# Layer 0 FFN of a four-layer transformer: the product of silu and up of three groups moved from VectorE to GpSimd

### What is the reference?

```python
def _L0_ffn_ref(x, w_gate, w_up, w_down):      # w_gate, w_up: 352 x 128; w_down: 128 x 352
    def fp4_quant_dequant(x):
        xb = x.reshape(shape[:-1] + (shape[-1] // 16, 16))
        scale = jnp.maximum(jnp.max(jnp.abs(xb), axis=-1, keepdims=True) / 6.0, 1e-12)
        idx = jnp.searchsorted(_MID, jnp.abs(xb / scale))
        return (_GRID[idx] * jnp.sign(xb / scale) * scale).reshape(shape)
    def fp4_linear(x, w):
        return jnp.einsum('bsk,nk->bsn', fp4_quant_dequant(x), fp4_quant_dequant(w))
    gate, y = fp4_linear(x, w_gate), fp4_linear(x, w_up)
    h = jax.nn.silu(gate) * y                   # the product that is moved
    return fp4_linear(h, w_down)

h = _layernorm(x) * (1 + cb) + sb
x = x + gb * _L0_ffn_ref(h, ...)                # layer 0; layer 1 begins with _layernorm(x)
```

### Which lines change?

The product of group 0 stays on VectorE. Those of groups 1 to 3 are issued by GpSimd, each after ScalarE's eight halves of that group, the product before it and, from group 2 on, the transposes that read its buffer of `hh`. Between them GpSimd issues the `deviations` of chunks 0 and 1; those of chunks 2 and 3 follow the last product.

```diff
+        def hidden(e, g):
+            flat = lambda a_: a_.rearrange("p t n -> p (t n)")
+            e.wait_ge(silu, 2 * (g + 1) * G)
+            if g >= 2:
+                e.wait_ge(h_tr, (g - 1) * G)
+            e.tensor_tensor(flat(hh[:, g % 2]), flat(sg[:, 0]), flat(sg[:, 1]), ALU.mult).then_inc(hid, 1)
...
-            def hidden(g):
-                flat = lambda a_: a_.rearrange("p t n -> p (t n)")
-                dv.wait_ge(silu, 2 * (g + 1) * G)
-                if g >= 2:
-                    dv.wait_ge(h_tr, (g - 1) * G)
-                dv.tensor_tensor(flat(hh[:, g % 2]), flat(sg[:, 0]), flat(sg[:, 1]), ALU.mult).then_inc(hid, 1)
...
-            hidden(0)
+            hidden(dv, 0)
...
                 for d in downs:
                     x_add(d)
-                for u_ in ups:
-                    hidden(u_)
...
-            for c in range(NCH):
+            for g in range(1, NG):
+                gp.wait_ge(hid, g)
+                hidden(gp, g)
+                if g >= 2:
+                    deviations(2, g - 2)
+            for c in range(NG - 2, NCH):
                 deviations(2, c)
```

### Where does the old version spend its time?

How to read it: one execution, slowest core, us unless ns; L and a number is a source line. 1 busy time by engine, 2 the same in 40 slices (tenths; PEclk the granted TensorE clock), 3 DMA queues, 4 the chain that set the end, 5 groups by cost and what they waited for, 6 DMA issues and landing times. The chain is left out here.

```text
span 1226.5 us, 18125 instructions
## 1 busy us (share of the span) xinstructions
PE 918.6 (75%) x5387; PEld 552.2 (45%) x5387; DVE 871.2 (71%) x1657; ACT 615.4 (50%) x1334; POOL 535.0 (44%) x541
## 2 busy tenths in 40 slices
PE   6978799998666857588888988579993750558882
PEld 3523355444354543122233322469893530448782
DVE  6787999999998377977878771754344589972223
ACT  3487797994322435066776668234342750123222
POOL 2067797998101324011111112245534686235643
PEclk9878899999768989589999899589997785669896
DMA  9000000000000202201111100611102000011113
GB/s 301 1 1 1 1 1 1 1 1 1 0 1 26 112 1 77 78 27 28 28 28 28 28 2 2 233 38 34 41 26 80 1 1 0 0 45 43 40 33 118
DMA packets 28013, 46.27 MB, mean 38 GB/s; under 512 B 8721, under 2 KB 16409, under 8 KB 26897
## 3 DMA queue, kind: packets, MB, share of 16 engines
q1 hardware_dynamic: 22672, 34.67, 8.7%
q0 software_dynamic: 4096, 8.35, 2.3%
q10 hardware_dynamic: 1152, 2.10, 0.5%
HBM read 34.46 MB, written 12.58 MB: 38 GB/s over the span
## 5 line engine op out<-in xcount | busy, mean ns | idle before, releaser
L2060 DVE TENSOR_REDUCE sb_l_mxp<-ps 128x2 f32<-128x1024 f32 (+3 forms) x152 | 171.6, 1164 | 40.2 <-PE ps L1873 39.0
L1050 POOL TENSOR_TENSOR sb_gs<-sb_hs,sb_xp 128x512 f32<-128x512 f32 x128 | 162.6, 1302 | 24.9 <-PE ps L682 14.2
L2003 ACT ACTIVATE sb_l_pT<-ps 128x512 f32<-128x512 f32 (+3 forms) x256 | 111.4, 519 | 75.5 <-PE ps L1928 74.4
L2930 PE MATMUL ps<-sb_hT,sb_f_shared 128*128 x936 | 127.1, 288 | 9.1 <-ACT sb_hT L2961 4.9
L682 PE MATMUL ps<-sb_gs,sb_ident 128*128 128x512 f32 x256 | 132.2, 607 | 0.2
L2930 PEld LDWEIGHTS ps<-sb_hT,sb_f_shared 128*128 128x128 f32 x936 | 118.9, 203 | 12.0 <-issue 11.8
L1928 PE MATMUL ps<-sb_l_qk 51*128 51x512 bf16 (+3 forms) x384 | 89.7, 338 | 18.2 <-ACT sb_l_pT L2003 8.0
L3028 POOL DMA_INDIRECT moe_y<-sb_f_rows,sb_f_rowi x64 | 64.4, 1006 | 77.3 <-DVE sb_f_rows L3000 60.2
L2939 PE MATMUL ps<-sb_sw_f_out,sb_f_hid 128*128 x624 | 87.2, 285 | 14.0 <-issue 5.4
L2969 ACT ACTIVATE sb_f_hid<-ps 128x512 f32<-128x512 f32 x78 | 46.6, 597 | 98.6 <-PE ps L2930 70.4
L2939 PEld LDWEIGHTS ps<-sb_sw_f_out,sb_f_hid 128*128 128x128 f32 x624 | 79.8, 200 | 16.1 <-issue 15.9
(11 more groups left out here) (410 smaller groups left out, 2118.1 us busy)
## 6 DMA issues: line engine op xcount, KB each, us to landing
sb_sw_f_in<-w_f_in SPq DMA_DIRECT2D x2, 2048.0 KB, 9.9
sb_sw_f_out<-w_f_out SPq DMA_DIRECT2D x2, 2048.0 KB, 12.4
sb_l_qk<-spill SPq DMA_DIRECT2D x112, 32.0 KB
spill<-sb_l_parts SPq DMA_DIRECT2D x12, 256.0 KB, 2.9
moe_y<-c_f_zero SPq DMA_DIRECT2D x1, 2048.0 KB, 9.6
sb_sw_f_up<-w_f_up SPq DMA_DIRECT2D x1, 2048.0 KB, 12.0
moe_h<-sb_f_rows SPq DMA_DIRECT2D x8, 256.0 KB, 4.6
sb_f_rows<-moe_y SPq DMA_DIRECT2D x8, 256.0 KB, 6.0
```

Of the source, the lines that this page charges most:

```text
L1050: gp.tensor_tensor(gs[:, q % SL, :], hs[:, q % SL, :], cs[:, k % 2, hf * CH:(hf + 1) * CH], ALU.mult).then_inc(times_c, 1)
L2003: ac.activation(pT[e % 3][:, h, 0:width], ps[:, bank[n_bank], 0:width], ACT.Exp, scale=L2_SCALE).then_inc(exped, 1)
L2060: dv.tensor_reduce(dst, src, AX_X, ALU.max).then_inc(max_out, 1)
L2930: m = pe.matmul(ps[:, 2 * (i % 2) + n, fs], own[:, i % 2, n, fs], xr[:, bass.ds(r, 1), :], start=True, stop=True)
```

### How fast was the old version?

| | |
|---|---|
| median of 3 runs | 1225.66 us (1220.49 to 1227.07) |
| the profiled execution | 1227.72 us, span 1226.5 us, mean granted clock 0.858 |
| VectorE busy | 871.2 us (71%) |
| TensorE busy | 918.6 us (75%) |
| ScalarE busy | 615.4 us (50%) |
| GpSimd busy | 535.0 us (44%) |
| first and last product of layer 0's FFN | start at 320.66 and 375.12 us |

### What was expected?

The prediction took VectorE's serial chain as the bound and summed +1.9 +1.5 +0 to about +3 us on 1225.66. It forecast 1228 us, 1222 to 1233, with a chance of 0.82 of within 0.5%.

### What happened to the run time?

The kernel needs nearly the same time, 0.32% more.

The changed kernel took 1230.88 us (median of 42 runs, 1223.98 to 1241.4) against 1226.62 us for the kernel before (42 runs): a ratio of 1.0032, 95% interval 1.002 to 1.0043, so 2.5 to 5.3 us more. The forecast was about 3 us more, in a range of 1222 to 1233 us.

A forecast was written before the change was run, and what follows sets the result against it.

The forecast's parts named there:

- The bound and the gain: From 315 to 391 us VectorE runs without a gap; three later products off it take 3 x 1.65 = 4.95 us away.
- The GpSimd product: A 1408-wide product on GpSimd: about 2.75 times the 1.28 us of a 512-wide one, 3.5 us.
- The net loss of groups 1 and 2: Silu is ready in the midst of FP4 steps; each loses about 1.9 us net, perhaps 1 less where a reduction overlaps.
- Group 3: FP4 could start at about 375.9 us, 0.9 sooner, less what the blocked normalisation takes: between -0.9 and +1 us.
- The sum: Over groups 1 to 3: +1.9 +1.5 +0, given as about +3 us in 1225.66.
- The reductions: In groups 1 and 2, perhaps 1 us less net loss where a reduction overlaps GpSimd's product.
- GpSimd holds VectorE up only a little: Strongest other side: nearly all of the 4.95 us is kept, kernel at about 1221 us; no chance of its own given.
- the product arrives too late on GpSimd: Main rival of the experiments, not in the prediction: product ready later on GpSimd, what waits is late; no chance given.

### Why was the prediction right?

- **The bound and the gain.** The prediction took VectorE's serial FP4 chain as the bound and put 4.95 us on the three products taken off it. Right: with the three products left out altogether, the kernel took 1220.88 us against 1225.39 for the kernel before in the same series, ratio 0.9955 (0.9935 to 0.9976), and VectorE's stretch from group 0's product to the last normalisation shrank from 76.05 to 71.27 us, by 4.8.
- **The main cause of the measured loss.** While GpSimd runs a product, a VectorE operation with two inputs in SBUF, or a scalar one, waits until it has ended; so the work that left VectorE came back as blocked time, and more of it. The prediction read this from two VectorE operations of the trace before, 1.71 and 1.38 us long beside GpSimd products instead of 0.69 and 0.43, and it was right. Beside the three GpSimd products of 3.15 us, VectorE's last FP4 step took 4.45 us instead of 1.63, a 128x32 scalar operation 2.99 instead of 0.18, and four normalisations 3.14 instead of 1.08: 7.7 us of waiting for 4.95 us of work removed. With the products left on VectorE, and one of the same size on GpSimd that nobody waits for, VectorE was held for 4.4 us, the stretch grew by 4.4 us, and the kernel took 1.0025 times as long as before (1.0001 to 1.0049): the hold alone costs time.
- **The sizes.** The GpSimd product was estimated at 3.5 us from one of 128x512; it took 3.15. The net loss of groups 1 and 2 was put at 1.9 and 1.5 us; both traces show 2.82 - 1.65 = 1.2 in each. Group 3 was put at 0, between -0.9 and +1; two traces show +0.4 and +1.0: its FP4 began as soon as the held normalisations had ended, and not when the product was ready. The sum was put at 3 us (its terms add up to 3.4); VectorE's share is 2.9 and 3.5 us in two traces, and the time rose by 4.3 us (2.5 to 5.3). That the sum came out so near is in part luck: groups 1 and 2 were put 1.1 us too high together, and group 3 up to 1.0 us too low. The kernel took 1230.88 us and not 1228; of these 2.9 us the larger difference is 1.3, the rounding of the forecast (1225.66 + 3 = 1228.66) 0.7, and the higher median of the kernel before over 42 runs, 1226.62 instead of 1225.66, is 1.0.
- **The reductions.** The prediction allowed for up to 1 us less where a reduction overlaps GpSimd's product, and its sum has 1.5 us once in place of 1.9. In neither trace of the changed kernel did one lie there, but the exception is real: beside the product on unused data a reduction kept its 0.69 us.
- **What the prediction did not have.** In one trace of the changed kernel TensorE's granted clock was 0.50 instead of 1.00 for about 3 us of the last down projections, and VectorE waited 1.6 us longer there. A second trace of the same kernel, and those of the three experiments, had 1.00 there, and the stretch of that second trace was still 3.5 us longer than before, so this is not the main cause. How often it happens in either kernel was not measured.
- **The rivals.** That GpSimd holds VectorE up only a little (which would have given 1221 us) fell: in groups 1 and 2 it held it for 2.8 us of its 3.15. Nor do the two engines merely run slower side by side: an operation of 0.18 us took 2.99 us and ended 0.03 us behind GpSimd's. That the product arrives too late on GpSimd fell as well: it was ready 7.0, 5.7 and 0.8 us before VectorE came to it, and VectorE never stood idle for it. With a second product put ahead of each moved one, all three groups paid, 13.3 us of held time against 7.7.
- **What stays open.** With that second product the stretch was 8.5 us longer than before, and the kernel only 3.4 to 8.1 us; where the rest went was not found. One trace of each kernel is too few to settle it: ahead of the stretch, before any edit acts, the six traces differ by 1.5 us (it begins between 319.18 and 320.66 us), and behind it two traces of the same changed kernel differ by 2.3 us. Nor is it shown how much of the 4.3 us beyond VectorE's 2.9 to 3.5 is real: the interval reaches down to 2.5.

The Trainium skill states this exclusion in "SBUF — State Buffer", section "SBUF: two separate sides": the port pair that VectorE and GpSimd share is an exclusive lock, held for the whole instruction, and VectorE needs it for operations with two SBUF inputs and for those in a two-port mode. The traces agree as to the kinds of operation: products in SBUF and scalar operations were held (0.18 to 2.99 us); the reduction (0.69), the reciprocal (0.35), a product with one operand in PSUM (0.42) and the norm statistics (0.87) were not. In which mode a scalar operation runs, no trace shows. The Trainium skill, in "GPSIMD Engine Reference", section "8. Key points", calls VectorE about twice as fast at elementwise work; here it is 1.62 against 3.15 us.

### What carries over to other kernels?

Work moved from VectorE to GpSimd is not off VectorE's path when both read SBUF: what is lost is what is left of GpSimd's instruction when VectorE comes to an operation with two SBUF inputs or to a scalar one. The same product took 1.62 us on VectorE and 3.15 us on GpSimd, and 2.1 to 2.8 us of that were lost again. By these rows the move would pay only where VectorE is idle or in instructions that are not held; no run here tried such a place. Before such a move, look in the trace for a place where both engines already run and see whether a VectorE instruction is far longer than usual and ends within its usual length behind GpSimd's; here four rows of the trace before showed it.

### What did the runs show of the hardware that was not expected?

- How small an operation can be and still be held: a 128x32 scalar operation of 0.18 us took 2.99 us beside a GpSimd product, an excess of 2.81 us; an FP4 step of 1.63 us had 2.82. The size of what is held says nothing about the loss; the rest of GpSimd's instruction does.
- GpSimd's product of a 128x1408 tensor with itself took 2.53 us, that of two different halves of a tensor 3.15 us. The tensors differ too, and no run separates the two.
- The place of the hold moved between two traces of the same kernel (in group 1 from the last FP4 step to the one before it, in group 2 from a 128x32 scalar operation to the bitwise step), and the amount there did not: 2.82 and 2.83, 2.81 and 2.82 us. In group 3, where the place stayed, the amount went from 2.06 to 2.68 us, as GpSimd's product began 0.88 us ahead of the normalisations in the first trace and 0.26 us ahead in the second.
